# The expert stage of a decoder layer: steps of two pairs of experts instead of one

### What does this kernel compute?

```python
def _routed_moe(x, topk_w, topk_ids, w_gate, w_up, w_down):
    ...
    buf = jnp.zeros((E, CAP + 1, H), x.dtype).at[se, slot].set(x[tok])[:, :CAP]
    h = jax.nn.silu(jnp.einsum('ech,ehf->ecf', buf, w_gate)) * jnp.einsum('ech,ehf->ecf', buf, w_up)
    out = jnp.einsum('ecf,efh->ech', h, w_down)
    gathered = out[se, jnp.minimum(pos, CAP - 1)] * valid.astype(x.dtype)[:, None]
    w = topk_w.reshape(-1)[order].astype(x.dtype)[:, None]
    return jax.ops.segment_sum(gathered * w, tok, num_segments=Tn)
...
y = _routed_moe(x, topk_w, topk_ids, w_gate, w_up, w_down)
shared = jax.nn.silu(x @ ws_gate) * (x @ ws_up) @ ws_down
return (y + shared).reshape(orig_shape)
```

### Which lines change?

A step k now handles two pairs: four gate and up products for them in a row into the same two PSUM banks, one SiLU and one hidden product over both, two transposes side by side and one copy of both, and the down products of both pairs of step k - 1 into two PSUM banks (4 and 7, before only 4). The output rows have four buffers, before two, and these lie in another region of SBUF. The combines of pairs 2k - 4 and 2k - 3 stand in step k, around two pieces of dispatch. The commands of SyncE and their counts are as before. In the diff, the old pair_step of each engine, is left out.

```diff
+PAIRS = NG * GP
+STEPS = PAIRS // 2
...
+        o_hl = cut([4, 2, C], F16, 2)
...
-        o_hl = cut([2, 2, C], F16, 2)
...
-            gu_bank, xs_bank, misc2, dn_bank = ps[:, 0:2], ps[:, 2], ps[:, 3], ps[:, 4]
+            gu_bank, xs_bank, misc2, dn_banks = ps[:, 0:2], ps[:, 2], ps[:, 3], (ps[:, 4], ps[:, 7])
...
+            def gate_and_up(k):
+
+                g, par = k // 2, k // 2 % 2
+                if k % 2 == 0:
+                    pe.wait_ge(xs_copied, CC * (g + 1))
+                    pe.wait_ge(ew_dma[g % 4], 48 * (g // 4 + 1))
+                if k >= 1:
+                    pe.wait_ge(h_ready, k)
+                for n in (2 * k, 2 * k + 1):
                     for c in range(CC):
                         for s in range(2):
+                            e = 2 * (n % GP) + s
+                            last = nc.tensor.matmul(gu_bank[SLOT * s:SLOT * (s + 1), n % 2, 0:2 * F],
                                                     xs[:, par, c, e, :], experts[g % 4][0][:, :, e, F * c:F * (c + 1)],
                                                     start=(c == 0), stop=(c == CC - 1))
+                last.then_inc(gu_filled, 1)
+
+            def transpose_hidden(k):
+
+                pe.wait_ge(h_ready, k + 1)
+                if k >= 1:
+                    pe.wait_ge(hT_copied, k)
+                if k == 0:
+                    pe.wait_ge(w_copied, 1)
+                if k % 2 and k // 2 + 1 < NG:
+                    pe.wait_ge(w_copied, k // 2 + 2)
+                for n in range(2):
+                    last = nc.tensor.transpose(misc2[0:F, P * n:P * (n + 1)], h_sb[:, n, :], ident[:])
+                last.then_inc(hT_filled, 1)
+
+            def down(k):
+
+                pe.wait_ge(hT_copied, k + 1)
+                w_dn = experts[k // 2 % 4][1]
+                for n in (2 * k, 2 * k + 1):
+                    if k >= 1:
                         pe.wait_ge(o_high, n - 1)
                         pe.wait_ge(o_low, n - 1)
                     for s in range(2):
+                        last = nc.tensor.matmul(dn_banks[n % 2][SLOT * s:SLOT * (s + 1), 0:C],
+                                                hT[:, n % 2, SLOT * s:SLOT * (s + 1)],
+                                                w_dn[0:F, 2 * (n % GP) + s, :], start=True, stop=True)
                     last.then_inc(dn_filled, 1)
+
+            def combine(n):
+
+                pe.wait_ge(o_high, n + 1)
+                pe.wait_ge(o_low, n + 1)
+                g, q = divmod(n, GP)
+                pe.wait_ge(dT_dma[g % 2], 16 * (g // 2 + 1))
+                final = n == PAIRS - 2
+                for c in range(CC):
+                    for hl in range(2):
+                        last = nc.tensor.matmul(batches(y_acc[:, c, :]), o_hl[:, n % 4, hl, P * c:P * (c + 1)],
+                                                by_batch(dispT[:, g % 2, :, q, :]), start=False,
+                                                stop=final and hl == 1, skip_group_check=True)
+                    if final:
+                        last.then_inc(y_filled, 1)
+                if not final:
+                    last.then_inc(comb_done, 1)
 
...
             transpose_shared()
             pe.wait_ge(pos_moved, 2)
-            pair_step(0, 0, first=True, parts="GD")
+            gate_and_up(0)
+            dispatch(1, 1, 0)
             shared_down(0)
-            pair_step(0, 1, first=True, parts="TG")
-            pe.wait_ge(hT_copied, 1)
-            slot_weights(0, 0, True, 0)
-            pair_step(0, 1, first=True, parts="DN")
             shared_down(1)
-            pe.wait_ge(w_copied, 1)
-            for q in range(2, 2 * GP):
-                pair_step(0, q, first=True)
-            for i in range(1, NG // 2 - 1):
-                for q in range(2 * GP):
-                    pair_step(i, q)
-
-            for q in range(2 * GP):
-                pair_step(NG // 2 - 1, q, parts="GTDCN" if q < GP else "GTCN")
-            pair_step(NG // 2, 0, parts="T")
-            pair_step(NG // 2, 0, parts="C")
-            pair_step(NG // 2, 0, parts="N")
+            slot_weights(0, 0, 0)
+            dispatch(1, 1, 1)
+
+            for k in range(1, STEPS):
+                transpose_hidden(k - 1)
+                gate_and_up(k)
+                down(k - 1)
+                if k >= 2:
+                    combine(2 * k - 4)
+                g = k // 2 + 1
+                if g < NG:
+                    dispatch(g, g % 2, 2 * (k % 2))
+                    dispatch(g, g % 2, 2 * (k % 2) + 1)
+                    if k % 2:
+                        slot_weights(g, g % 2, k)
+                if k >= 2:
+                    combine(2 * k - 3)
+            transpose_hidden(STEPS - 1)
+            combine(PAIRS - 4)
+            down(STEPS - 1)
+            combine(PAIRS - 3)
+            combine(PAIRS - 2)
...
+            def silu(k):
+                act.wait_ge(gu_filled, k + 1)
+                if k >= 1:
+                    act.wait_ge(h_ready, k)
+                nc.scalar.activation(act_g[:], gu_bank[:, :, 0:F], ACT.Silu).then_inc(silu_done, 1)
+            def high_rows(n):
+                act.wait_ge(dn_filled, n + 1)
+                act.wait_ge(w_copied, n // GP + 1)
+                if n >= 4:
+                    act.wait_ge(comb_done, n - 3)
+                nc.scalar.activation(o_hl[:, n % 4, 0, :], dn_banks[n % 2][:, 0:C], ACT.Copy,
+                                     scale=ws_slot[:, n // GP % 2, n % GP:n % GP + 1]).then_inc(o_high, 1)
...
+            silu(0)
+            move_rows(1, 1, 0)
+            for k in range(1, STEPS):
+                silu(k)
+                high_rows(2 * k - 2)
+                high_rows(2 * k - 1)
+                if k // 2 + 1 < NG:
+                    move_rows(k // 2 + 1, (k // 2 + 1) % 2, k % 2)
+            high_rows(PAIRS - 2)
+            high_rows(PAIRS - 1)
...
+            def hidden_rows(k):
+                dve.wait_ge(silu_done, k + 1)
+                if k >= 1:
+                    dve.wait_ge(hT_filled, k)
+                nc.vector.tensor_tensor(h_sb[:], act_g[:], gu_bank[:, :, F:2 * F], ALU.mult).then_inc(h_ready, 1)
+            def copy_hidden(k):
+                dve.wait_ge(hT_filled, k + 1)
+                if k >= 1:
+                    dve.wait_ge(dn_filled, 2 * k)
+                nc.vector.tensor_copy(hT[:].rearrange("p n s -> p (n s)"), misc2[0:F, 0:2 * P]).then_inc(hT_copied, 1)
+            def low_rows(n):
+                dve.wait_ge(o_high, n + 1)
+                nc.vector.scalar_tensor_tensor(o_hl[:, n % 4, 1, :], dn_banks[n % 2][:, 0:C],
+                                               ws_slot[:, n // GP % 2, n % GP:n % GP + 1], o_hl[:, n % 4, 0, :],
+                                               ALU.mult, ALU.subtract).then_inc(o_low, 1)
+            hidden_rows(0)
             chained(nc.vector.tensor_copy(w16[:, :, :, 0], r1[:]))
             chained(nc.vector.tensor_tensor(w16[:, :, :, 1], r1[:], w16[:, :, :, 0], ALU.subtract))
             group_weights(0, 0)
+            build(1, 1, 1)
+            group_weights(1, 1)
             move_weights(0, 0)
...
+            for k in range(1, STEPS):
+                g = k // 2 + 1
+                copy_hidden(k - 1)
+                if k % 2 == 0 and g < NG:
+                    build(g, g % 2, 1)
+                hidden_rows(k)
+                low_rows(2 * k - 2)
+                low_rows(2 * k - 1)
+                if k % 2 == 0 and g < NG:
+                    group_weights(g, g % 2)
+                if k % 2 and g + 1 < NG:
+                    build(g + 1, (g + 1) % 2, 0)
+                if k % 2 and g < NG:
+                    move_weights(g, g % 2)
+            copy_hidden(STEPS - 1)
+            low_rows(PAIRS - 2)
+            low_rows(PAIRS - 1)
```

More of the change, by code:

```diff
@@ L1021, in dispatch, with slot_weights @@
                     last.then_inc(xs_filled, 1)
-            def slot_weights(g, par, first, n):
+            def slot_weights(g, par, copied):
                 pe.wait_ge(w_built, g + 1)
-                if not first:
-                    pe.wait_ge(hT_copied, n)
+                if copied:
+                    pe.wait_ge(hT_copied, copied)
                 for q in range(GP):
@@ L1056, in pair_step @@
                     for c in range(CC):
                         for s in range(2):
-                            e = 2 * gq + s
-                            last = nc.tensor.matmul(gu_bank[SLOT * s:SLOT * (s + 1), q % 2, 0:2 * F],
+                            e = 2 * (n % GP) + s
+                            last = nc.tensor.matmul(gu_bank[SLOT * s:SLOT * (s + 1), n % 2, 0:2 * F],
                                                     xs[:, par, c, e, :], experts[g % 4][0][:, :, e, F * c:F * (c + 1)],
@@ L1066, in pair_step @@
+            def down(k):
[3 more added lines that the diff above has]
+                    if k >= 1:
                         pe.wait_ge(o_high, n - 1)
```

(46 more changed lines are left out.)

### Where does the old version spend its time?

One profiled execution on the slowest core, in us unless ns is written; L12 is line 12 of the kernel. 1 busy time (PEld: TensorE's weight loads), 2 busy tenths in 40 slices (PEclk: granted clock), 3 DMA queues, 4 the chain that ended last, 5 costly groups with the idle time before them and its releaser, 6 DMA issues.

```text
span 448.2 us, 7664 instructions
## 1 busy us (share of the span) xinstructions
PE 420.6 (94%) x2812; PEld 244.4 (55%) x2812; DVE 350.8 (78%) x673; ACT 280.4 (63%) x378; POOL 63.5 (14%) x60
## 2 busy tenths in 40 slices
PE   7999999599999998998999999999988999999992
PEld 5698644245455454454555456555875555555551
DVE  4598669999999879899999998879679555555444
ACT  4547749969968659868859888758533333333333
POOL 4152510600060050050050010000300000000000
PEclk9999999989999999999999999999999999999997
DMA  8952327899999999999999999989999999999301
GB/s 265 371 134 57 86 70 134 157 182 198 220 197 186 179 174 198 221 190 185 213 198 202 161 202 191 198 142 198 194 282 209 253 229 273 256 247 251 69 0 42
DMA packets 234765, 83.03 MB, mean 185 GB/s; under 512 B 194472, under 2 KB 234216, under 8 KB 234472
## 3 DMA queue, kind: packets, MB, share of 16 engines
q1 hardware_dynamic: 234490, 82.31, 91.1%
q10 hardware_dynamic: 238, 0.23, 0.1%
HBM read 33.83 MB, written 0.46 MB: 77 GB/s over the span
## 4 chain that ended last, share of the span: by engine, by line
PE 59%; DVE 21%; DMA 8%; SPq 6%; issue 2%; ACT 2%; DVEq 0%; ACTq 0%
PE ps L844 10%; DVE ra L1524 9%; DVE ra L1499 7%; DMA ra<-ra 7%; PE ps L1059 6%; PE ps L1086 5%; PE ps L1017 5%; PE ps L801 3%; PE ps L803 3%; PE ps L802 3%; PE ps L894 3%; PE ps L1070 3%; PE ps L856 3%; SPq L425 2%; PE ps L771 2%
## 5 line engine op out<-in xcount | busy, mean ns | idle before, releaser
L1524 DVE SCALAR_TENSOR_TENSOR ra<-ra,rr 128x1500 f16<-128x1500 f32 x56 | 109.8, 1961 | 8.2 <-DMA ra<-ra 7.7
L844 PE MATMUL ps<-ra,c 128*128 128x448 f16 x504 | 103.2, 352 | 3.7 <-DVE oT L1532 2.7
L1218 ACT ACTIVATE ra<-ra,nm 128x1500 f32<-128x1500 f32 x56 | 86.5, 1545 | 27.5 <-DVE nm L1499 27.5
L1499 DVE CUSTOM_DVE_ANT_0 ra<-ps,rb 128x1500 f32<-128x1500 f32 x56 | 96.3, 1720 | 6.5 <-PE ps L803 4.7
L1227 ACT ACTIVATE ra<-ra,rr 128x1500 f16<-128x1500 f32 x56 | 86.0, 1536 | 16.6 <-issue 16.6
L844 PEld LDWEIGHTS ps<-ra,c 128*128 128x128 f16 x504 | 48.3, 98 | 48.4 <-issue 5.2
L801 PE MATMUL ps<-rb,rc 128*128 128x500 f16 x168 | 63.7, 379 | 4.9 <-ACT rb L1196 4.9
L803 PE MATMUL ps<-rb,rc 128*128 128x500 f16 x168 | 63.5, 378 | 0.0
L802 PE MATMUL ps<-rb,rc 128*128 128x500 f16 x168 | 63.3, 377 | 0.0
L1314 ACT ACTIVATE rb<-ps 128x96 f32<-128x96 f32 x32 | 8.0, 250 | 51.7 <-PE ps L1059 51.7
L529 POOL CAST c<-rb 128x1536 f16<-128x1536 f32 x8 | 11.7, 1464 | 140.2 <-DMA rb<-in_ctx 130.3
(11 more groups left out here) (212 smaller groups left out, 565.2 us busy)
## 6 DMA issues: line engine op xcount, KB each, us to landing
ra<-in_L_ffn_w_gate SPq DMA_DIRECT2D x6, 768.0 KB, 5.6
ra<-in_L_ffn_w_up SPq DMA_DIRECT2D x6, 768.0 KB, 8.8
ra<-in_L_ffn_w_down SPq DMA_DIRECT2D x6, 768.0 KB, 10.6
rb<-in_ctx SPq DMA_DIRECT2D x16, 256.0 KB
ra<-in_L_xattn_Wq SPq DMA_DIRECT2D x1, 2048.0 KB, 10.0
ra<-in_L_xattn_Wo SPq DMA_DIRECT2D x1, 2048.0 KB, 17.9
ra<-ra SPq DMA_TRANSPOSE x124, 4.3
rb<-in_ctx SPq DMA_DIRECT2D x8, 192.0 KB
```

Source lines behind the costliest of these rows:

```text
L844: last = nc.tensor.matmul(o, c16[:, (g // 2) % 4, ch, t, :], PT[:, ph, t, cols], start=(t == 0 and ch == 0 and ph == 0), stop=(t == KT - 1 ...
L1218: nc.scalar.activation(sc[:, n % 3, :], sc[:, n % 3, :], ACT.Exp, bias=nm[:, n % 3:n % 3 + 1], scale=-1.0, accum_out=rs[:, n % 3:n % 3 + 1 ...
L1499: nc.vector.tensor_tensor_reduce(out=sc[:, n % 3, :].rearrange("p (k s) -> p k s", s=KB), in0=ps[:, NB * (n % 2):NB * (n % 2 + 1), 0:KB], ...
L1524: nc.vector.scalar_tensor_tensor(PL[:, m % 2, 0:SK], sc[:, m % 3, :], rr[:, m % 3:m % 3 + 1], PH[:, m % 2, 0:SK], ALU.mult, ALU.subtract). ...
```

### How fast was the old version?

| what | value |
|---|---|
| time, median of 3 | 448.86 us (447.99 to 452.42) |
| profiled execution, its own time | 449.92 us |
| its span | 448.2 us |
| TensorE busy, of the span | 420.6 us (94%) |
| VectorE busy | 350.8 us (78%) |
| ScalarE busy | 280.4 us (63%) |
| mean granted clock of TensorE | 0.991 |
| expert stage on TensorE | about 343.5 to 437 us |

### Faster or slower?

Run time went down by 0.8%.

| | before | after |
|---|---|---|
| time, median of 9 | 449.41 us | 446.68 us |
| profiled execution, its own time | 449.92 us | 445.72 us |
| its span | 448.2 us | 444.0 us |
| TensorE busy | 420.6 us | 415.6 us |
| VectorE busy | 350.8 us | 346.5 us |

The ratio of after to before is 0.992, with a 95% interval of 0.990 to 0.994: 2.7 to 4.5 us saved. The two medians lie 2.7 us (0.6%) apart.

A forecast was written before the change was run, and what follows sets the result against it. The prediction took TensorE to set the expert stage's time, 2.86 us a pair. From 448.9 us it took 4.1 for borders paid once per two pairs, giving 444.8, perhaps 444.7 with the ends; range 442.6 to 448.2.

The forecast's parts named there:

- The price per border: Expert stage, TensorE: about 0.27 us a pair not streaming; paid once per two pairs, saving 0.135 us a pair, 4.1 us.
- change of the kind of product: TensorE: about 0.11 us lost where fp32 down gives way to fp16, about 0.16 around transpose, gate and down.
- Banks and buffers save nothing by themselves: Extra banks and buffers: claimed to save nothing alone, as nothing waited there.
- the ends: First step loses overlap, weights' move 0.7 us later; merged SiLU, products, copies give about as much back; perhaps 444.7 us.
- a delay of 0.7: Step 1, with no combine: two tile builds of 568 ns delay the weights' move by an estimated 0.7 us.
- The feared way out: Dispatch-matrix transposes start later; landings 2 us over in six groups cost 12 us: 457 us; slower by over 1%: 0.06.

### Why was the prediction right?

The kernel became faster by 0.8% (ratio 0.992), and its median of 446.68 us lies within the predicted range of 442.6 to 448.2; the single figure, 444.7 us, was 2 us too low.

**The main cause.** In the expert stage TensorE hardly ever waits for another engine, but it does not stream all the time. Gate, up and down products are narrow: they use 64 of the 128 columns of the array, half of it; transposes use 96, dispatch and combines all 128. Each unbroken run of narrow products costs 0.26 us beyond streaming: 0.15 on entering it (eight passes take 0.80 us right behind a transpose or combine, and 0.65 within a run) and 0.11 on leaving it (a combine takes 0.86 instead of 0.76 us). With one pair per step there is such a run for every pair, with two pairs per step one for every two. That turned 11.83 us per four pairs into 11.31 and the stage from 93.60 us into 89.97. With TensorE's order of products and combines put back to one pair at a time from step 2 on, and every bank, buffer and merged instruction kept, the whole gain went: a ratio of 1.0026 (1.0007 to 1.0045) to the kernel before, and a stage of 94.61 us, of which 0.8 us is a side effect at the transposes.

**The price per border was read rightly.** The prediction compared rates within one pair, 4 x 448 columns in 0.76 us against 4 x 384 in 0.76 us, and found 0.27 us a pair that were not streaming. The traces gave 0.26 for each run.

**The name of the price was too loose.** The prediction put one part of it where fp32 gives way to fp16 and spoke of a change of the kind of product. With a single fp32 transpose put inside the fp32 run each step grew by 0.28 us; with two fp32 transposes put inside the fp16 combine it did not grow at all (stage 89.97 us in both). The border that costs is the one between products of 64 columns and those of 96 or 128. The Trainium skill, "TensorEngine Tiling (Array Packing)", section "Key Properties", says that a change of the tiling mode drains the engine, while going from tile to tile within a mode does not; the traces agree, with 0.15 and 0.11 us at the change and nothing between the gate and up and the down products, which share a width. That a drain is what the time goes into, no run here shows.

**Banks and buffers save nothing by themselves.** That held: alone they gave a ratio of 1.0004 (0.9983 to 1.0024). The new order needs the second bank, as the down products of both pairs follow each other at once.

**The size of the gain and the ends.** The prediction counted 4.1 us over 30 pairs and 0.1 us gained at the two ends, 4.2 us; the stage gave 3.63. Of the 0.57 us that are missing, half lies in the middle. From the transpose ahead of gate and up of the fifth pair to the one ahead of the 29th, 24 pairs, 70.97 us (356.09 to 427.06) became 68.02 (352.94 to 420.96): 2.95 us instead of 24 x 0.135 = 3.24. There 0.12 us is missing because a run costs 0.26 and not 0.27 us, and 0.17 us because the first two transposes of that stretch show 0.39 us in place of 0.22. Ahead of them TensorE stood still for 0.59 us, as the slot weights came late (the prediction estimated a delay of 0.7); before, it had stood still for 0.31 us near the start. The other 0.28 us lies at the ends, which the prediction expected to balance. At the very end the last down products stand between two combines and are a narrow run of their own: the eight passes take 1.01 us instead of 0.86, and the combine behind them pays the border again. Before, the last pair's down product had run in the shadow of the copy of the sum.

**The feared way out did not occur.** The prediction gave 457 us if the DMA transposes landed too late, now that the combines which release them come later. They did start later: the third of them was issued at 364.50 us, before at 361.89. But they landed in a median of 5.8 us, before 7.2, and TensorE never waited for one.

**The rest of the distance** to 444.7 us has two parts. The unchanged kernel had a median of 448.86 us over the three executions that the forecast started from and 449.41 us over nine, which is 0.55 us. Taken from 449.41, the stage's 3.63 us would give 445.8 us; the median of the changed kernel is 0.9 us above that. Its nine executions lie between 445.60 and 447.41 us, and the profiled one, 445.72, is among the quickest, so the 0.9 us may be scatter ahead of the stage; its cause stays open.

### What carries over to other kernels?

A TensorE that the profile calls busy for 10.00 us of every 10 can still be losing 9% of its time (0.26 of 2.86 us); compare the rate per column of each group in the chain of waits with that of its neighbours. Where narrow products (64 columns here) and wider ones alternate, put the narrow ones of several units into one run and count the runs: 0.26 us each in this kernel. Extra banks and buffers are only the means, and pay nothing if the order on TensorE stays.

### What did the runs show of the hardware?

A border shows in the weight loads too. The weight loads of the changed kernel, by time (start us, us, engine, line, operation, idle before):

```profile
370.02 1.17 PEld L1050 LDWEIGHTS ps<-ra 128*64 128x64 f32 x16 [0.18 <-issue]
371.22 0.74 PEld L1077 LDWEIGHTS ps<-ra,rb 96*64 96x64 f32 x8
372.34 0.49 PEld L1091 LDWEIGHTS ps<-ra,rc 128*128 128x128 f16 x4 [0.39 <-issue]
372.92 1.26 PEld L1019 LDWEIGHTS ps<-ra,rb 128*128 128x128 f16 x8
```

At both borders the load comes late. The loader stands idle for 0.39 us before the first full-width load behind the narrow products, and that load begins together with its matmul, at 372.34 us; the first load of a narrow run begins at 370.02 and its matmul at 370.03. Where the width stays, the load runs ahead: that of the dispatch, behind a combine, begins at 372.92 and its matmul at 373.11, and that of down, behind gate and up, at 371.22 and 371.38. That the late loads are what the 0.26 us goes into was not tried.

Narrow fp32 passes run in twos. The 512 columns of the product of the shared expert (L1003, 128 columns of the array) take 1.72 us for four passes, 0.84 ns a column; the 192 of gate and up take 0.65 us for eight, 0.42 ns a column. A narrow pass is not streamed faster, though: its passes start in twos, 6 to 7 ns apart, with 162 ns from two to the next two, and 162 ns for 192 columns is again 0.84 ns a column. So two narrow passes take the time that one full-width pass of as many columns would take at that rate. Turning the order in which the two halves of the array are served changes gate and up by only 0.05 us in 16 passes. The records do not tell which half a pass used, so it is likely but not shown that two passes that overlap run in different halves.
